# Last edge layer: index blocks in a ring of four, attribute rows gathered in runs of 64 edges

**Trace summary.** The page is one execution under the profiler, slowest core; times in us unless marked ns, Lnnn a source line. Parts: engine busy times, 40 slices in busy tenths (PEclk is TensorE's granted clock), DMA queues, the critical chain, the costliest instruction groups (busy, mean ns, idle before and its releaser), DMA issues. The chain is left out here.

```text
span 5897.7 us, 76397 instructions
## 1 busy us (share of the span) xinstructions
PE 2022.4 (34%) x17486; PEld 1715.5 (29%) x17487; DVE 3072.4 (52%) x4614; ACT 789.5 (13%) x1153; POOL 3059.1 (52%) x3260
## 2 busy tenths in 40 slices
PE   2002112111100645666664478884966000000001
PEld 1002112111100535555552477784932000000000
DVE  9337656677645468888882455653444122222221
ACT  0301011111186011111110000010033000000000
POOL 0236777777600066655422677751000677777774
PEclk9655555555555678888885566765988555555555
DMA  9420000000097434433211333333076322222221
GB/s 401 169 37 5 5 6 6 6 7 6 12 318 256 178 66 76 79 71 69 62 31 49 42 50 56 61 49 147 2 293 269 48 49 54 56 52 49 51 49 37
DMA packets 339052, 490.35 MB, mean 83 GB/s; under 512 B 212815, under 2 KB 245008, under 8 KB 338848
## 3 DMA queue, kind: packets, MB, share of 16 engines
q0 software_dynamic: 115664, 134.53, 14.4%
q1 hardware_dynamic: 206384, 271.09, 13.5%
q10 hardware_dynamic: 16800, 82.74, 3.5%
HBM read 365.83 MB, written 122.29 MB: 83 GB/s over the span
## 5 line engine op out<-in xcount | busy, mean ns | idle before, releaser
L1763 POOL DMA_INDIRECT gathered<-TAB,gat_idx x1000 | 967.1, 967 | 481.8 <-issue 291.5
L919 POOL DMA_INDIRECT PAIR<-pair,pair_at x876 | 864.0, 986 | 333.7 <-issue 332.8
L2279 POOL DMA_INDIRECT e_rows<-FEATURES,e_idx x876 | 838.7, 957 | 272.2 <-issue 268.1
L1826 PE MATMUL banks<-at_z,ident 128*128 128x156 f32 (+1 forms) x4900 | 788.8, 337 | 170.1 <-DVEq L1955 170.0
L1826 PEld LDWEIGHTS banks<-at_z,ident 128*128 128x128 f32 x4900 | 780.0, 241 | 176.5 <-issue 176.4
L2387 DVE TENSOR_TENSOR e_z<-e_rows,e_attr 128x512 f32 x116 | 80.3, 692 | 920.4 <-DMA e_rows<-FEATURES,e_idx 829.0
L2458 PE MATMUL banks<-ident,oxt 128*64 128x128 f32 x25 | 6.7, 419 | 1320.4 <-ACT oxt L2446 1320.4
L823 PE MATMUL banks<-differs,ident_b 128*128 128x32 bf16 (+32 forms) x3175 | 191.8, 229 | 653.4 <-DVEq L682 630.9
L2458 PEld LDWEIGHTS banks<-ident,oxt 128*64 128x64 f32 x25 | 3.3, 156 | 1321.7 <-issue 1320.5
L823 PEld LDWEIGHTS banks<-differs,ident_b 128*128 128x128 bf16 x3175 | 187.3, 117 | 657.3 <-issue 657.3
L1795 PE MATMUL banks<-own_thirds,ident_b 128*128 128x468 bf16 (+1 forms) x900 | 263.8, 409 | 303.1 <-ACT at_z L1971 259.7
(11 more groups left out here) (412 smaller groups left out, 4342.6 us busy)
## 6 DMA issues: line engine op xcount, KB each, us to landing
PAIR<-fill ACTq DMA_DIRECT2D x25, 3200.0 KB, 34.2
rows<-PAIR SPq DMA_DIRECT2D x100, 800.0 KB
prow<-PAIR SPq DMA_DIRECT2D x25, 3200.0 KB
at_codes<-CODES SPq DMA_DIRECT2D x50, 768.0 KB
KEPT<-A SPq DMA_DIRECT2D x25, 800.0 KB, 15.4
A<-KEPT SPq DMA_DIRECT2D x25, 800.0 KB, 22.8
gathered<-TAB,gat_idx POOLq DMA_INDIRECT x1000
PAIR<-pair,pair_at POOLq DMA_INDIRECT x876, 2.1
```

The source lines that it names most:

```text
L919: pool.indirect_dma_start(g["PAIR"], at, pair[:, k, c, :], None, bounds_check=OFF - 1, oob_is_err=False).then_inc(rest_out if j else first ...
L1763: pool.indirect_dma_start(G[:, b, c, :], None, left, at).then_inc(g_in[b], 16)
L1826: mm = pe.matmul(bank(g, 4)[:, 0:wd], g["ident"][:, :], z[:, b, k, :], start=(k == 0), stop=(k == NS - 1))
L2279: pool.indirect_dma_start(G[:, k, c, :], None, table, at).then_inc(g_in[q], 16)
```

**Old kernel.**

| what | value |
|---|---|
| median of three runs | 5893.64 us (5886.1 to 5895.53) |
| profiled execution, its own time | 5899.41 us |
| its span in the trace | 5897.7 us |
| POOL busy, whole span | 3059.1 us (52%) |
| DVE busy, whole span | 3072.4 us (52%) |

**Computes.**

```python
h = maximum(layernorm(x), 0)
msg = relu(h[src] + edge_attr_64)          # (103125, 64), float32
agg = segment_sum(msg, dst, 3125)
out = relu(((1 + eps) * h + agg) @ W.T + b)
x = x + out
```

**Patch.** One indirect attribute gather now brings 64 edges per node (eight blocks, 16 KB per partition) in place of 16 (two blocks, 4 KB). It has an index column of its own, loaded into a ring of four. The indices of a block come with one load into a ring of four, made once the block that used the ring place is consumed. The gathers signal semaphores that belong to ring places instead of to quarters of a block, and the four gathers ahead of the loop that primed the old counts are gone.

```diff
--- before.py
+++ after.py
@@ -42,6 +42,7 @@
 GS = SB * GB
 NO_ROW = NP
 RING = 4
+RUN = 8
 U = E // S + T + E // (P * S) + 4
 OFF = NP * NP
 BIG = 1.0e30
@@ -2214,8 +2215,9 @@
     with ExitStack() as ctx:
         s = Scope(nc, ctx)
         G = s.sb("e_rows", [P, RING, B, D])
-        AT = s.sb("e_attr", [P, RING, 2, B * D])
-        gi = s.sb("e_idx", [P, GB], I32)
+        AT = s.sb("e_attr", [P, RING, RUN, B * D])
+        gi = s.sb("e_idx", [P, RING, GB], I32)
+        ri = s.sb("e_run_idx", [P, RING, 2], I32)
         z = s.sb("e_z", [P, B, D])
         acc = s.sb("e_acc", [P, D])
         part = s.sb("e_part", [P, D])
@@ -2224,82 +2226,84 @@
         g_free = s.sem("e_g_free")
         attr_in = s.sem("attr_in")
         blank_ready = s.sem("e_blank_ready")
-        idx_in, g_in = [[s.sem(f"{n}{q}") for q in range(Q)] for n in ("e_idx_in", "e_g_in")]
+        idx_in, run_in, first_in, rest_in = [[s.sem(f"{n}{k}") for k in range(RING)] for n in
+                                             ("e_idx_in", "e_run_in", "e_first_in", "e_rest_in")]
         tile_steps, block_steps = s.sem("et_steps"), s.sem("eb_steps")
         block = ctx.enter_context(nc.Block())
         T_STEPS, B_STEPS = 2, 4
-        PART = BQ * 16
+        HALF = HB * 16
+
+        def ring(eng, n, work):
+
+            with eng.If((n & 2) < 1):
+                with eng.If((n & 1) < 1):
+                    work(0)
+                with eng.Else():
+                    work(1)
+                eng.sem_inc(g[turns[eng]], 1)
+            with eng.Else():
+                with eng.If((n & 1) < 1):
+                    work(2)
+                with eng.Else():
+                    work(3)
+                eng.sem_inc(g[turns[eng]], 1)
+
+        turns = {}
 
         @block.sync
         def _(sp):
-            whole = sp.alloc_register(f"sp_whole_{s.id}")
-            sp.reg_mov(whole, 0)
+            turns[sp] = "sp_turns"
             runs = sp.alloc_register(f"sp_runs_{s.id}")
             sp.reg_mov(runs, 0)
-
-            def load_part(q, base, j, n):
-
-
-                wait_count(sp, g_in[q], n * PART + 16, g["sp_turns"])
-                a, w = (1 + q * BQ, BQ) if q else (0, 1 + BQ)
-                sp.dma_start(gi[:, a:a + w], g["GIDX"][:, bass.ds(block_column(nc, base, j) + a, w)])\
-                    .then_inc(idx_in[q], 16)
-
             with sp.Fori(0, T) as t:
-                halves = halves_of(sp, g, t)
                 blocks, before = sizes_of(sp, g, t)
                 base = sp.value_load(g["info"][0:1, 3, bass.ds(t, 1)], min_val=0, max_val=U)
                 with sp.Fori(0, blocks) as j:
-
-                    wait_count(sp, attr_in, sp.snap(runs, min_val=0, max_val=SB * U) * 16 + 16, g["sp_turns"])
-                    for q in range(Q // 2):
-                        load_part(q, base, j, before + j)
-                    with sp.If((j & 1) < 1):
+                    n = before + j
+                    wait_count(sp, g_free, n + 1, g["sp_turns"])
+                    with sp.If((j & (RUN - 1)) < 1):
+
+                        def load_start(k):
+                            sp.dma_start(ri[:, k, :], g["GIDX"][:, bass.ds(block_column(nc, base, j), 2)])\
+                                .then_inc(run_in[k], 16)
+
+                        ring(sp, sp.snap(runs, min_val=0, max_val=SB * U), load_start)
                         sp.reg_add(runs, runs, 1)
                     with sp.Else():
                         sp.sem_inc(g["sp_turns"], 1)
-                    with sp.If(halves > 2 * j + 1):
-                        n = sp.snap(whole, min_val=0, max_val=SB * U)
-                        for q in range(Q // 2, Q):
-                            load_part(q, base, j, n)
-                        sp.reg_add(whole, whole, 1)
-                    with sp.Else():
-                        sp.sem_inc(g["sp_turns"], 1)
+
+                    def load_block(k):
+                        sp.dma_start(gi[:, k, :], g["GIDX"][:, bass.ds(block_column(nc, base, j), GB)])\
+                            .then_inc(idx_in[k], 16)
+
+                    ring(sp, n, load_block)
 
         @block.gpsimd
         def _(pool):
-            whole = pool.alloc_register(f"pool_whole_{s.id}")
-            pool.reg_mov(whole, 0)
-
-            def gather_part(q, n, k):
-
-                wait_count(pool, idx_in[q], n * 16 + 16, g["pool_turns"])
-                for c in range(q * BQ, (q + 1) * BQ):
-                    at = bass.IndirectOffsetOnAxis(ap=gi[:, 1 + c:2 + c], axis=0)
-                    pool.indirect_dma_start(G[:, k, c, :], None, table, at).then_inc(g_in[q], 16)
+            turns[pool] = "pool_turns"
+
+            def gather_half(k, lo, landed):
+
+                for c in range(lo, lo + HB):
+                    at = bass.IndirectOffsetOnAxis(ap=gi[:, k, 1 + c:2 + c], axis=0)
+                    pool.indirect_dma_start(G[:, k, c, :], None, table, at).then_inc(landed[k], 16)
 
             def gather_run(k):
-                at = bass.IndirectOffsetOnAxis(ap=gi[:, 0:1], axis=0)
+                at = bass.IndirectOffsetOnAxis(ap=ri[:, k, 0:1], axis=0)
                 pool.indirect_dma_start(AT[:, k].rearrange("p b w -> p (b w)"), None, g["edge_attr_64"], at)\
                     .then_inc(attr_in, 16)
 
             def gather(n, k, both):
-                for q in range(Q // 2):
-                    gather_part(q, n, k)
+                wait_count(pool, idx_in[k], (n >> 2) * 16 + 16, g["pool_turns"])
+                gather_half(k, 0, first_in)
                 with pool.If(both):
-                    m = pool.snap(whole, min_val=0, max_val=SB * U)
-                    for q in range(Q // 2, Q):
-                        gather_part(q, m, k)
-                    pool.reg_add(whole, whole, 1)
+                    gather_half(k, HB, rest_in)
                 with pool.Else():
 
                     pool.memset(G[:, k, HB:B, :], -BIG).then_inc(blank_ready, 1)
                 pool.sem_inc(g["pool_turns"], 1)
 
 
-            for q in range(Q):
-                at = bass.IndirectOffsetOnAxis(ap=g["nid_i"][:, 0:1], axis=0)
-                pool.indirect_dma_start(G[:, RING - 1, q, :], None, table, at).then_inc(g_in[q], 16)
             at = bass.IndirectOffsetOnAxis(ap=g["nid_i"][:, 0:1], axis=0)
             pool.indirect_dma_start(AT[:, RING - 1, 0, 0:D], None, table, at).then_inc(attr_in, 16)
             runs = pool.alloc_register(f"pool_runs_{s.id}")
@@ -2312,44 +2316,27 @@
                     wait_count(pool, g_free, n + 1, g["pool_turns"])
 
 
-                    with pool.If((j & 1) < 1):
+                    with pool.If((j & (RUN - 1)) < 1):
                         u = pool.snap(runs, min_val=0, max_val=SB * U)
-                        wait_count(pool, idx_in[0], n * 16 + 16, g["pool_turns"])
                         wait_count(pool, attr_in, u * 16 + 16, g["pool_turns"])
-                        with pool.If((u & 2) < 1):
-                            with pool.If((u & 1) < 1):
-                                gather_run(0)
-                            with pool.Else():
-                                gather_run(1)
-                            pool.sem_inc(g["pool_turns"], 1)
-                        with pool.Else():
-                            with pool.If((u & 1) < 1):
-                                gather_run(2)
-                            with pool.Else():
-                                gather_run(3)
-                            pool.sem_inc(g["pool_turns"], 1)
+
+                        def bring(k):
+                            wait_count(pool, run_in[k], (u >> 2) * 16 + 16, g["pool_turns"])
+                            gather_run(k)
+
+                        ring(pool, u, bring)
                         pool.reg_add(runs, runs, 1)
                     with pool.Else():
                         pool.sem_inc(g["pool_turns"], 1)
-
-                    with pool.If((n & 2) < 1):
-                        with pool.If((n & 1) < 1):
-                            gather(n, 0, halves > 2 * j + 1)
-                        with pool.Else():
-                            gather(n, 1, halves > 2 * j + 1)
-                        pool.sem_inc(g["pool_turns"], 1)
-                    with pool.Else():
-                        with pool.If((n & 1) < 1):
-                            gather(n, 2, halves > 2 * j + 1)
-                        with pool.Else():
-                            gather(n, 3, halves > 2 * j + 1)
-                        pool.sem_inc(g["pool_turns"], 1)
+                    ring(pool, n, lambda k: gather(n, k, halves > 2 * j + 1))
 
         @block.vector
         def _(dve):
-            whole = dve.alloc_register(f"v_whole_{s.id}")
+            turns[dve] = "v_turns"
+            whole = [dve.alloc_register(f"v_whole{k}_{s.id}") for k in range(RING)]
             short = dve.alloc_register(f"v_short_{s.id}")
-            dve.reg_mov(whole, 0)
+            for k in range(RING):
+                dve.reg_mov(whole[k], 0)
```

(29 more changed lines are left out.)

**Forecast.** The prediction took GpSimd's chain of gathers to bound the stage. 49 us for 39 fewer gathers and 6 us at the start made 55 us, 5894 to 5839; 2 us given back made 5841 us, range 5828 to 5872.

**Outcome.** Run time went down by 1.4%.

The changed kernel takes 5805.24 us (median of four, 5802.7 to 5814.3) against 5892.91 us (5886.1 to 5895.53) for the kernel before: 87.7 us less, ratio 0.9858 with a 95% interval of 0.9846 to 0.987. The profiled execution took 5814.3 us, span 5811.8 us.

A forecast was written before the change was run, and what follows sets the result against it.

The forecast's parts named there:

- GpSimd bounds the stage, at a pitch of 1.25 us: In this stage GpSimd's gathers follow each other at about 0.96 us plus a 0.30 us gap, whether 32 KB or 512 KB.
- 64 attribute gathers become 25, worth 49 us: Attribute gathers of the stage: runs of eight blocks leave 25, removing 39 gathers at 1.25 us, 49 us.
- the feared slower way: GpSimd's gather time grows with bytes per partition from 16 KB: 72 us more, about 5912 us; slower overall given 0.07.
- the ring for the indices has little to give: Index loads hardly hold GpSimd up, 4.1 us of the stage's 1262 us, so a ring for them gains little.
- its 55 us: Predicted sum of savings in the stage, from fewer attribute gathers (49 us) and the stage's start (6 us).
- the start of the stage: Four priming gathers go (5 us), most of a 4.87 us wait may go too; 6 us counted in all.
- the bytes are hidden: Gather queue: 52 MB against 33.5 MB, a run some 10 us, queue under half full; the four-block ring hides later rows.

**Why the prediction was wrong, and where it was right.**

The forecast was 5841 us, with a range of 5828 to 5872 us; the changed kernel took 5805.2 us, 23 us below that range. The count of gathers was right; what bringing the indices early is worth was taken as next to nothing, and it was about 40 us.

| kernel | us | stage, us | attribute gathers, busy + idle | row gathers, busy + idle |
|---|---|---|---|---|
| before | 5892.9, 5898.2 | 1254.6 | 122.7 | 1110.9 |
| index ring alone, runs of 16 edges | 5856.7 | 1216.6 | 82.0 | 1118.0 |
| runs of 64 edges alone, old index buffer | 5894.6 | 1258.9 | 70.9 | 1166.7 |
| both, as changed | 5805.2 | 1173.9 | 33.4 | 1124.1 |
| both, index load held back | 5945.0 | 1305.0 | 39.4 | 1249.0 |
| both, GpSimd's index waits fourfold | 5815.6 | 1169.4 | 33.3 | 1119.2 |

The 5892.9 us of the kernel before belong with the 5805.2 us of the changed one, the 5898.2 us with all the others.

The main cause: GpSimd's chain of gathers bounds the stage, and the change both takes 39 gathers out of it and, by bringing the indices early, takes out the waits between them. The ring alone, with all 64 attribute gathers kept, made the kernel 41.5 us faster. On that ring, the longer run shortened the stage by another 42.7 us (1216.6 to 1173.9). Runs of 64 edges alone on the old index buffer changed the time by nothing measurable (5894.6 against 5898.2 us). Holding the index load of the ring back until the first half of the previous block had landed made the stage 131.1 us longer than the changed one's (1305.0 against 1173.9). With GpSimd's waits for indices made fourfold the ratio to before was 0.9859, against 0.9858 for the change: it is the time at which the indices arrive, not the waits or register work.

**Right: GpSimd bounds the stage, at a pitch of 1.25 us.** Behind a gather that waits for nothing the next one starts 1.25 us later, before and after. That GpSimd's busy and idle time add up to the stage (81.1 us counted, 80.7 us measured) is bookkeeping; that it is the bound is shown by the kernel times, which followed what was taken out of its chain, while VectorE's add still had 836.8 us of idle time before it.

**Right: 64 attribute gathers become 25, worth 49 us.** The trace after has 25, and on the ring the step shortened the stage by 42.7 us; the attribute gathers gave 48.6 us, and 6.1 us went to longer row gathers (1118.0 to 1124.1 us), most of it no more than two executions differ by (1119.2 us with the fourfold waits). But this gain is not the longer run's own: it needs the index ring, which the prediction did not see. Without it, loads for the first block behind a run were issued while the 2 MB were in flight and landed with them; one took 7.6 us against 1.7 us elsewhere.

**Right: the feared slower way did not come.** It was that GpSimd's time for a gather grows with its bytes. A gather of 2 MB takes GpSimd 949 ns, one of 512 KB took 965 ns. The Trainium skill, page "Perfetto Trace Analysis", section on the DMA instruction of GpSimd, says that the end which the profiler reports there is that of the descriptor generation, with the movement of the data not in it; the trace agrees, since four times the bytes left the duration as it was, and by its semaphore a 2 MB run landed 8.4 us (median) after its start.

**Wrong: "the ring for the indices has little to give".** This is the step that failed. It read the 4.1 us that the group of row gathers put down to index loads as all that they cost. But at the start of a tile the first gather to need new indices is an attribute gather, and the idle time of 60.9 us before the 64 of them stood under "issue". At the normal gap of 0.30 us they should have had 19 us; the 42 us above that were waits for indices, 37 us of them behind the 13 half blocks (40.8 us of idle time before, 2.2 us after). With the indices in a ring and all 64 gathers kept, the 60.9 us fell to 21.6 us. The prediction had the row in front of it and used only its duration. With about 40 us more, its 55 us become 95; less the row gathers' 13 us they are 82 us, against 80.7 us in the stage.

**Missed: the row gathers grew.** Their mean went from 957 to 977 ns, 17.5 us over 876 of them. It is 971 ns with the ring and short runs, 968 with the late load, 972 with the fourfold waits, 962 with long runs on the old buffer, so it goes mainly with the ring. The traces show where it sits. In all six kernels the row gathers during which VectorE did not run its maximum with 0 (`tensor_scalar`, 128x512, 0.43 us, L2379 after) had a mean of 944 to 946 ns and none took 1 us. In the kernel before 113 gathers overlapped that instruction, with a mean of 1052 ns, in the changed one 135, with a mean of 1149 ns. Before, it mostly began 0.3 to 0.5 us into the gather; after, 77 times 0.5 to 0.9 us into it. One of them after:

```profile
4760.71 1.40 POOL L2289 DMA_INDIRECT e_rows<-FEATURES,e_idx  x1 [0.30 <-issue]
```

```profile
4761.45 0.43 DVE L2379 TENSOR_SCALAR e_z<-e_z 128x512 f32<-128x512 f32 x1 [0.16 <-DVE e_z L2377]
```

So the ring moved VectorE's work against the gathers. This is a coincidence in six traces; no run moved that instruction alone.

**Partly right: the start of the stage.** It was put at 6 us less. The four priming gathers were worth 4.99 us (4568.93 to 4573.92). The wait behind them stayed, 4.87 us before and 4.22 us after, as the first index load is still waited for.

**Right for the changed kernel only: the bytes are hidden.** The gather queue was busy 27.4% against 23.9%, and no wait came of it as long as indices were loaded a ring ahead; a run landed after 8.4 us (median), where some 10 us were reckoned. Where an index load was issued behind a run and needed at once, it did: with the load held back, GpSimd waited 8.03 us behind a 2 MB run, and 13 such loads landed 4.6 to 7.1 us after their issue, 0.15 to 0.19 us after the run, against 1.7 us away from a run. The Trainium skill, page "DMA: Bandwidth & Descriptors", section on queues, rings and completion order, says that each DMA engine goes round between the queues that have work, a packet at a time, so that a small load shares the engines with a large one; the trace agrees in direction, with 4.6 to 7.1 against 1.7 us.

**What to carry to other kernels.**

Compare the idle time in front of every group on the bounding engine with count times its normal gap, whatever releaser it is put down to: here 60.9 us against 64 x 0.30 = 19 us told of 42 us of waits, of which the ring freed 39 us. A single index buffer ties the next load to the landing of everything that read it, so the shortest block of gathers, here half a block with 5 us, sets the wait. And in these traces small loads that were issued while a 2 MB gather was in flight landed with it, so ask of a longer transfer which small loads behind it are needed soon. Make such buffers a ring before making a transfer beside them longer; the 39 gathers saved were worth nothing on the old buffer and 42.7 us on the ring.

**What the runs showed of the hardware.**

- GpSimd's time for an indirect gather over 128 partitions did not depend on its bytes: 957 ns for 32 KB, 965 ns for 512 KB, 949 ns for 2 MB, each with a gap of 0.30 us to the next. The data landed 2.4, 4.3 and 8.4 us (medians) after the start.
- Index loads of 4.5 KB that were issued 1.6 to 4.2 us behind a 2 MB gather landed 4.6 to 7.1 us after their issue in place of 1.7 us, in 13 of 13 cases 0.15 to 0.19 us after the gather itself.
- Three more satisfied semaphore waits per block on GpSimd (116 blocks) did not lengthen the stage (1169.4 against 1173.9 us, two executions).
- Row gathers of 1.2 to 1.47 us among those of 0.95 us: 5 of 876 before, 9 with long runs on the old buffer, 49 to 58 in the four kernels with the ring. Each of them overlapped VectorE's `tensor_scalar` on 128x512 values, and no row gather that did not overlap it took 1 us. No run moved that instruction alone, so that it is the cause is not shown.
